# A nucleus search whose last four tiles are searched as two pairs, in a fused two-layer graph network on one core

## The edit

The last quad of step 0 (tiles 12 to 15) leaves the common loop and gets a function of its own. Tiles 12 and 13 go through all four rounds and the finish first, while the pairs of the quad before are checked. Then tiles 14 and 15 do, and the masks and the check of tiles 12 and 13 stand at the beginning of their search. Where a round has two tiles, the check stands behind the first pass (with four tiles: behind the third). Two of the copies for the next step's projections (`qk_low`) stand in other places. GpSimd adds tiles 11 and 12 ahead of its wait for the flags of the last pair.

```diff
                     z_first(2 * k)
-            for t in range(NT - 5, NT):
+                elif k == NP - 2:
+                    z_first(2 * k - 1)
+                    z_first(2 * k)
+            for t in range(NT - 3, NT):
                 z_first(t)
...
-                    if meanwhile and len(passes) == 3:
+                    if meanwhile and len(passes) == n - 1:
                         meanwhile(passes[-1])
...
-            def probe_round(s, T, n, meanwhile=None):
-
-                C = parts(T, G4)[0]
+            def probe_round(s, T, n, meanwhile=None, width=G4):
+
+                C, B = parts(T, width)
...
-                    link(dve.tensor_tensor(cur[:, C, 0], lo[:, C, 0], step[:, :, n], ALU.mult))
+                    link(dve.tensor_tensor(cur[:, C, 0], lo[:, C, 0], step[:, B, n], ALU.mult))
                 else:
-                    interpolate(s, T, G4, main)
-                probe(T, G4, main, meanwhile)
-
-            def finish_search(s, T):
+                    interpolate(s, T, width, main)
+                probe(T, width, main, meanwhile)
+
+            def finish_search(s, T, width=G4):
...
+            def last_quad_by_pairs():
+
+                T = NT - G4
+                k = T // 2 - 2
+                half = len(PROBES[0]) // 2
+                begin(T)
+                for h in range(2):
+                    keep_pair(0, k + h)
+                    probe_round(0, T, half * h, lambda latest: check_pair(0, k + h, latest), 2)
+                    release_pair(0, k + h)
+                    for n in range(half * h + 1, half * (h + 1)):
+                        probe_round(0, T, n, None, 2)
+                qk_low(1, 0, qk_banks[0])
+                qk_low(1, 1, qk_banks[1])
+                finish_search(0, T, 2)
+                dve.nop()
+                fresh()
+                keep_pair(0, k + 2)
+                probe_round(0, T + 2, 0, lambda latest: check_pair(0, k + 2, latest), 2)
+                release_pair(0, k + 2)
+                for n in range(1, len(PROBES[0])):
+                    probe_round(0, T + 2, n, None, 2)
+                    if n == 1:
+                        qk_low(1, 2, qk_banks[0])
+                finish_search(0, T + 2, 2)
+                dve.nop()
+                fresh()
+                keep_pair(0, k + 3)
+                inverse_sums()
+                check_pair(0, k + 3)
+                release_pair(0, k + 3)
+                qk_low(1, 3, qk_banks[1])
...
-                for q in range(1, NQ):
+                for q in range(1, NQ - 1 if s == 0 else NQ):
...
-                        elif s == 0 and h == 1:
-                            qk_low(1, 0, qk_banks[0])
-                            qk_low(1, 1, qk_banks[1])
...
-                k = (S0 + NT) // 2 - 2
-                keep_pair(s, k)
-                keep_pair(s, k + 1)
                 if s == 0:
-                    inverse_sums()
-                    qk_low(1, 2, qk_banks[0])
-                    for h in range(2):
-                        check_pair(s, k + h)
-                        release_pair(s, k + h)
-                    qk_low(1, 3, qk_banks[1])
+                    last_quad_by_pairs()
                 else:
+                    k = (S0 + NT) // 2 - 2
+                    keep_pair(s, k)
+                    keep_pair(s, k + 1)
```

More of the change, by code:

```diff
@@ L996, in probe_round @@
                 elif PROBES[s][n] == "g":
-                    link(dve.tensor_tensor(cur[:, C, 0], lo[:, C, 0], step[:, :, n], ALU.mult))
+                    link(dve.tensor_tensor(cur[:, C, 0], lo[:, C, 0], step[:, B, n], ALU.mult))
                 else:
-                    interpolate(s, T, G4, main)
-                probe(T, G4, main, meanwhile)
-            def finish_search(s, T):
+                    interpolate(s, T, width, main)
+                probe(T, width, main, meanwhile)
+            def finish_search(s, T, width=G4):
                 if s == 0:
-                    interpolate(s, T, G4, main)
-                    near_end(T, G4, main)
-                    settle(cur, T, G4, main)
-                else:
-                    settle(hi, T, G4, main)
+                    interpolate(s, T, width, main)
+                    near_end(T, width, main)
+                    settle(cur, T, width, main)
+                else:
+                    settle(hi, T, width, main)
+            def last_quad_by_pairs():
[29 more added lines that the diff above has]
+                qk_low(1, 3, qk_banks[1])
             def keep_pair(s, k):
```

## What the kernel has to compute

```python
logits = Q @ W2 @ K.T / TAU
idx = jnp.argsort(-logits, axis=1)
vals = jnp.take_along_axis(logits, idx, axis=1)
csum = jnp.cumsum(jax.nn.softmax(vals, axis=1), axis=1)
k_i = jnp.sum(csum < P_NUC, axis=1) + 1
...
masked = jnp.where(keep, logits, -jnp.inf)
return jax.nn.softmax(masked, axis=1)
...
for s in range(STEPS):
    A = _adj_from_feats(Xa, W1, W2, W3)
    Xf = Rf @ Xf
    Xb = Rb @ Xb
    Xa = A @ Xa
    Z = Z + (Xf @ U1[s] + Xb @ U2[s] + Xa @ U3[s])
```

## Where the time went without the edit

| what | before |
|---|---|
| time, median of 3 runs | 1709.4 us (1705.2 to 1710.11) |
| profiled execution: its time, its span | 1705.48 us, 1703.7 us |
| mean granted TensorE clock | 0.867 of full speed |
| busy, share of the span: TensorE | 1162.7 us, 68% |
| VectorE | 1281.3 us, 75% |
| ScalarE | 556.2 us, 33% |
| GpSimd | 221.1 us, 13% |
| chain that ended last: VectorE, TensorE, ScalarE, issue, GpSimd | 45%, 25%, 13%, 12%, 2% |

### One profiled run, no edit

The page is one execution under the profiler, slowest core; times in us unless marked ns, Lnnn a source line. Parts: engine busy times, 40 slices in busy tenths (PEclk is TensorE's granted clock), DMA queues, the critical chain, the costliest instruction groups (busy, mean ns, idle before and its releaser), DMA issues.

```text
span 1703.7 us, 13768 instructions
## 1 busy us (share of the span) xinstructions
PE 1162.7 (68%) x4548; PEld 807.7 (47%) x4548; DVE 1281.3 (75%) x2044; ACT 556.2 (33%) x1220; POOL 221.1 (13%) x145
## 2 busy tenths in 40 slices
PE   4788794996848999505875487419502629888887
PEld 2456573675536444203442344215402527777776
DVE  2798878777861899189797889889895366877876
ACT  3455343452212526902754275401100120111111
POOL 0000101100101002000100111011103111432320
PEclk9899897997969999856988698759856769999999
DMA  4023011011000102100110011000200000212211
GB/s 149 25 93 119 16 69 59 24 65 68 10 4 15 48 31 93 62 0 1 41 52 32 1 43 51 31 0 25 75 0 22 1 1 1 78 58 83 79 59 37
DMA packets 22567, 73.23 MB, mean 43 GB/s; under 512 B 2864, under 2 KB 10992, under 8 KB 16336
## 3 DMA queue, kind: packets, MB, share of 16 engines
q1 hardware_dynamic: 16192, 60.86, 10.1%
q10 hardware_dynamic: 4608, 6.29, 1.0%
q0 software_dynamic: 1680, 5.12, 0.9%
HBM read 63.87 MB, written 8.39 MB: 42 GB/s over the span
## 4 chain that ended last, share of the span: by engine, by line
DVE 45%; PE 25%; ACT 13%; issue 12%; POOL 2%; DVEq 1%; DMA 1%; ACTq 0%; POOLq 0%
PE pM L1240 20%; DVE junk L816 8%; ACT u L514 8%; DVE low L896 5%; DVE low L856 3%; DVE top L858 3%; PE pL L1240 3%; DVE gz L1197 3%; DVE em L898 3%; DVE ew L1181 2%; DVE nmax L794 2%; DVE em L885 2%; ACT ew L692 2%; PE pM L1350 2%; DVE ew L1212 1%
## 5 line engine op out<-in xcount | busy, mean ns | idle before, releaser
L1350 PE MATMUL pM<-ident,em 128*128 128x128 f32 x448 | 67.4, 300 | 324.2 <-DVE dinv L1057 322.4
L1240 PE MATMUL pM<-g,adjb 128*128 128x512 f32 x512 | 222.9, 592 | 0.5 <-ACT g L581 0.5
L1350 PEld LDWEIGHTS pM<-ident,em 128*128 128x128 f32 x448 | 58.5, 155 | 340.3 <-DVE dinv L1057 330.2
L549 ACT ACTIVATE emt<-pM 128x512 f32<-128x512 f32 x128 | 70.5, 595 | 442.4 <-PE pM L1350 442.3
L816 DVE SCALAR_TENSOR_TENSOR junk<-ew,cur 128x2048 uint8<-128x2048 f32 x88 | 203.9, 2371 | 5.3 <-issue 4.5
L1240 PE MATMUL pM<-r,emt 128*128 128x256 f32 x512 | 129.2, 409 | 36.8 <-ACT emt L549 36.8
L1240 PEld LDWEIGHTS pM<-g,adjb 128*128 128x128 f32 x512 | 97.1, 190 | 117.7 <-issue 115.8
L1240 PEld LDWEIGHTS pM<-r,emt 128*128 128x128 f32 x512 | 103.6, 207 | 59.8 <-ACT ta L571 26.8
L1240 PE MATMUL pM<-g,em 128*128 128x257 f32 x512 | 115.5, 382 | 14.8 <-DVE em L1188 14.8
L1240 PE MATMUL pM<-xc,emt 128*128 128x256 f32 x512 | 123.2, 395 | 3.4 <-ACT emt L549 2.4
L1240 PE MATMUL pM<-xc,adjb 128*128 128x257 f32 x512 | 119.9, 388 | 7.7 <-ACT ew L491 5.3
(11 more groups left out here) (279 smaller groups left out, 2036.4 us busy)
## 6 DMA issues: line engine op xcount, KB each, us to landing
adjb<-in_adjt SPq DMA_DIRECT2D x48, 1024.0 KB, 4.8
pu_spill<-pub ACTq DMA_DIRECT2D x16, 256.0 KB, 2.2
pub<-pu_spill SPq DMA_DIRECT2D x16, 256.0 KB, 5.1
r<-in_x SPq DMA_DIRECT2D x1, 2048.0 KB, 8.6
z_spill<-aux POOLq DMA_DIRECT2D x16, 128.0 KB, 2.1
xc<-z_spill POOLq DMA_DIRECT2D x1, 2048.0 KB, 9.7
g<-in_x SPq DMA_DIRECT2D x1, 2048.0 KB, 11.2
out_x<-ew ACTq DMA_DIRECT2D x16, 128.0 KB, 1.7
```

Of the source, the lines that this page charges most:

```text
L549: act.activation(emt[:, 4 * c:4 * c + 4, :], pT[1 - c % 2][:, :], ACT.Copy).then_inc(s_et, 1)
L1240: return pe.matmul(out, lhs, rhs, start=(k == 0), stop=(k == n - 1))
L1350: ins = pe.transpose(pT[1 - c % 2][:, m * P:(m + 1) * P], columns(em_of(T), T, i), ident[:, :])
```

## Expected

VectorE's search was taken to set the pace, with TensorE following; the last release moving 41 us against 23 us saved put step 0's end about 18 us later. Forecast 1727 us, between 1718 and 1734.

## Measured

Slower: a run takes 0.95% more time than it did.

| what | before | after |
|---|---|---|
| time, median of 4 runs | 1707.7 us (1705.2 to 1710.11) | 1723.85 us (1723.28 to 1724.78) |
| ratio after / before, 95% interval | | 1.0095 [1.0077, 1.0114] |
| profiled execution: its time, its span | 1705.48 us, 1703.7 us | 1724.23 us, 1722.4 us |
| mean granted TensorE clock | 0.867 | 0.860 |
| VectorE busy | 1281.3 us | 1290.1 us |

The kernel became 16.15 us slower, and step 0 ends 16.0 us later. VectorE's busy time rose by only 8.8 us, so the share of busy time does not show the loss.

What follows compares the result with a forecast made beforehand.

Steps and rivals of the forecast that it cites:

- Up to the check of tiles 10 and 11 nothing gets earlier, although fewer passes stand there.: Step 0 up to that check: removed passes only turn into waiting; both orders stand at 446.58 at the same time.
- A round of two tiles 6.2 us, a finish about 14.: VectorE's split search: a round falls from 10.8 us for four tiles to about 6.2, a finish from 23.8 to about 14.
- First pair masked at 472.6, released at 487.5; second pair masked at 527, released at 537; TensorE done near 560.: Times in us for tiles 12 and 13, then 14 and 15, in step 0; TensorE ended at 541.85 before.
- The sum of flags starts some 6.2 us late each time.: GpSimd's flag sums for both last pairs: each start some 6.2 us late; sums starting at once would take back 12 us.
- Saving two tiles on TensorE, 23 us, against 41 us by which the last release moves.: End of step 0: TensorE has two tiles left after the last release, saving 23 us, less than its 41 us delay.
- The additions of tiles 11 and 12 ahead of the last flags keep the order free of a circular wait and are off the path.: GpSimd in step 0: its earlier additions prevent a circular wait and are off the path; no size given.
- The rival way to no loss: Last two checks: sums start at once, branches cost nothing, taking back 12 and 7 us, about 1708 us; "the same" had chance 0.06.

## Afterwards

### Why the prediction was right

Before two masked tiles are released to TensorE, GpSimd sums their flags and VectorE reads the sum and branches on it (a check). The main cause of the loss: searched in two pairs, the last quad needs two of these sums with next to nothing for VectorE to run beside them, and the two checks hold it up for 8.24 and 9.11 us. With these two checks left out, and with them the waits for the sums, the new order took 1709.6 us instead of 1723.85, and the last release came 17.0 us earlier; the old order without the same checks took 1710.2. The two orders are then level.

The forecast was 1727 us, 18 us slower; 1723.85 was measured, 16.15 slower. Point by point:

- *Up to the check of tiles 10 and 11 nothing gets earlier, although fewer passes stand there.* It held but for 1.7 us. With one pass instead of three ahead of each check, VectorE waited longer: 8.03 and 7.60 us instead of 4.44 and 3.89. The last passes of these rounds, with the wait ahead of them in brackets, in the timeline of VectorE of the kernel before and then of the changed one:

```profile
402.69 2.35 DVE L816 SCALAR_TENSOR_TENSOR junk<-r,cur 128x2048 uint8<-128x2048 f32 x1 [4.44 <-issue]
...
440.42 2.35 DVE L816 SCALAR_TENSOR_TENSOR junk<-r,cur 128x2048 uint8<-128x2048 f32 x1 [3.89 <-issue]
```

```profile
401.38 2.35 DVE L819 SCALAR_TENSOR_TENSOR junk<-g,cur 128x2048 uint8<-128x2048 f32 x1 [8.03 <-issue]
...
438.73 2.35 DVE L819 SCALAR_TENSOR_TENSOR junk<-g,cur 128x2048 uint8<-128x2048 f32 x1 [7.60 <-issue]
```

  The second of these passes began 1.7 us earlier than before, mostly because GpSimd's sum of the flags took 0.49 us instead of 2.23; VectorE now waited while it ran, where it had run a pass beside it (the last section). The forecast took the sum to be as long in either order. That offset is nearly all by which the later points missed.
- *A round of two tiles 6.2 us, a finish about 14.* The chain has 6.3 (498.79 to 505.13) and 13.8 (451.55 to 465.35).
- *First pair masked at 472.6, released at 487.5; second pair masked at 527, released at 537; TensorE done near 560.* The trace has 471.2, 485.6, 525.2, 535.7 and 557.85, each 1.3 to 2.2 us earlier than forecast.
- *The sum of flags starts some 6.2 us late each time.* It held: 5.96 and 5.65 us in the chain, and the time fell by 10.5 us when an idle sum on GpSimd, run ahead of each flag sum, took the lag (1713.35 us). The forecast gave no reason for the lag.
- *Saving two tiles on TensorE, 23 us, against 41 us by which the last release moves.* The release that TensorE waits for moved by 39.7 us (496.02 to 535.70), and TensorE's work behind it shrank by 23.7 (45.8 to 22.15): 16.0 left. VectorE's waits for the two checks are 8.24 and 9.11 us of the 39.7; the rest, about 22, is the longer search, and hiding two tiles pays for that.
- *The additions of tiles 11 and 12 ahead of the last flags keep the order free of a circular wait and are off the path.* This sentence was wrong on both counts. With the additions put back behind the last sum, the kernel ran, and took 1722.96 us. They decide which of two waits ends last: ahead of the sum, they make GpSimd change over once more before it; behind the sum, ScalarE and TensorE wait for them with tile 13. The second late start, which the forecast counted, exists only because these additions stand between the two sums: with them behind, the second sum started at once. The total hardly depends on it, since one wait replaces the other.

The rival way to no loss was that the sums start at once and the branches cost nothing, which takes back 19 us and gives about 1708. With both checks left out the kernel took 1709.6 us; that is 14.2 us less, with step 0 ending 16.6 us earlier, so the two gaps were priced 2 to 3 us too high for this stage. In the changed kernel they are there.

### What to carry to other kernels

Splitting a batch to overlap one engine's search with another's products also splits every exchange between engines that the batch did once. Count the exchanges that nothing runs beside any more: here two of them, a 6 us start, a sum and a 3 us branch each, turned a split that would have broken even into 16 us of loss. Where an engine alternates between two kinds of work, have it do the next kind once ahead of the wait, as the idle sum did here for 10.5 us, before the order of the work is judged.

### What the runs showed of the hardware

In the lines shown GpSimd needs 5.7 to 6.2 us to go from additions to a sum over partitions and 6.7 to 7.6 us to go back, and nothing from one sum to the next (back to back, 0.96 us for two). The Trainium skill's page "GPSIMD Engine Reference", section "Terminology", speaks of kernel libraries that an instruction loads on GpSimd at run time, and gives no time for it; that the 6 us are such a load would fit, but no run here shows what is loaded.

After the register is read, the branch past the repair of flagged tiles took VectorE 3.1 to 3.4 us before its next instruction started in four places (3.17, 3.12, 3.36, 3.38). The Trainium skill's page "Advanced Engine Details and Errata", section "Control Flow Timing", gives a compare-and-branch about 108 ns; here the measurement decides, and the trace does not tell what the rest is. Nor is it paid everywhere: in the kernel before, the first of the two last checks has no such gap. VectorE branches (L1041) at 495.02, is busy with a copy (L788), and reads the register of the second check (L1036) 0.7 us later:

```profile
495.02 0.07 DVEq L1041
495.09 0.33 issue
495.42 0.22 DVE kl L788
...
495.71 0.30 DVEq L1036
496.02 0.17 DVE dinv L1057
```

A sum over partitions took about 0.49 us where VectorE waited, and up to 2.2 us where passes of VectorE ran beside it: the sum for tiles 10 and 11 in the changed kernel, and the one for tiles 12 and 13 in the new order without the last two checks:

```profile
434.04 0.49 POOL L370 PARTITION_ALL_REDUCE flagi<-flags  x1 [6.37 <-issue]
```

```profile
477.98 2.20 POOL L370 PARTITION_ALL_REDUCE flagi<-flags  x1 [14.38 <-issue]
```

The latter took 0.49 us in the changed kernel, where VectorE waits for it. That the passes slow the sum fits these times; it was not tried by itself.

The profiled spans differ by 18.7 us where the medians differ by 16.15. The 2.7 us by which step 0's loss of 16.0 falls short of that lie ahead of the second block's scores on GpSimd, where the chain shows a piece of "issue" of 9.19 us in the kernel before and 12.23 in the changed one. The two kernels without checks have 11.12 and 11.53 there, 1.9 and 2.3 of the 4.3 and 4.7 us by which their profiled spans exceed that of the kernel before. In the chain of the kernel before and then of the changed one:

```profile
1434.29 9.19 issue
1443.52 3.61 POOL ew L453
```

```profile
1450.03 12.23 issue
1462.30 3.61 POOL ew L456
```

Nothing there was edited. Whether this lag follows from the place of the instructions or varies from run to run was not tried.
